# Splitting GpSimd's first injection of a Mamba scan into two halves

**Profiler page.** How to read it: one execution, slowest core, us unless ns; L and a number is a source line. 1 busy time by engine, 2 the same in 40 slices (tenths; PEclk the granted TensorE clock), 3 DMA queues, 4 the chain that set the end, 5 groups by cost and what they waited for, 6 DMA issues and landing times. The chain is left out here.

```text
span 507.2 us, 7096 instructions; the slowest of 8 cores (503.7 to 507.2 us)
## 1 busy us (share of the span) xinstructions
PE 409.4 (81%) x2128; PEld 252.7 (50%) x2128; DVE 417.8 (82%) x823; ACT 347.6 (69%) x598; POOL 340.0 (67%) x203
## 2 busy tenths in 40 slices
PE   8999347777777777777777777788998988998985
PEld 4745324444444444444444444456556866556763
DVE  1747889999999999999999999955677856677843
ACT  2139458888888888888888888951565832535731
POOL 2140199999999999999999999942552324342310
PEclk9699659999999999999999999997998999997999
DMA  8601553443533434434335333001530000030000
GB/s 236 174 1 22 188 146 125 142 130 125 146 125 126 146 126 125 145 125 147 125 124 146 127 124 124 2 0 57 173 83 2 2 1 1 1 85 0 1 1 23
DMA packets 17032, 46.96 MB, mean 93 GB/s; under 512 B 2402, under 2 KB 5140, under 8 KB 16740
## 3 DMA queue, kind: packets, MB, share of 16 engines
q1 hardware_dynamic: 16532, 46.11, 29.1%
q0 software_dynamic: 176, 0.33, 0.4%
q10 hardware_dynamic: 288, 0.08, 0.1%
HBM read 44.11 MB, written 0.57 MB: 88 GB/s over the span
## 5 line engine op out<-in xcount | busy, mean ns | idle before, releaser
L1442 POOL TENSOR_TENSOR arena<-arena 128x1712 f32<-128x1712 f32 x64 | 249.1, 3893 | 29.6 <-DVE arena L1138 29.6
L1183 DVE TENSOR_TENSOR_SCAN arena<-ps,arena 128x580 f32<-128x580 f32 x128 | 181.4, 1417 | 0.1
L866 ACT ACTIVATE ps<-arena 128x1024 f32<-128x1024 f32 x128 | 143.3, 1119 | 39.0 <-DVE arena L1183 34.6
L567 PE MATMUL ps<-ident,arena 128*128 128x128 f32 x512 | 83.2, 285 | 67.4 <-DVE arena L1183 52.4
L574 PE MATMUL ps<-arena,ident 128*128 128x512 f32 x256 | 131.9, 598 | 0.5 <-ACT arena L876 0.5
L567 PEld LDWEIGHTS ps<-ident,arena 128*128 128x128 f32 x512 | 54.7, 142 | 131.1 <-DVE arena L1183 105.4
L876 ACT ACTIVATE arena<-ps,arena 128x256 f32<-128x256 f32 x256 | 104.8, 459 | 1.1 <-PE ps L567 0.8
L1174 DVE SCALAR_TENSOR_TENSOR arena<-ps,arena 128x444 f32<-128x444 f32 x128 | 76.7, 599 | 2.7 <-issue 2.7
L1493 POOL TENSOR_TENSOR arena<-arena 128x512 f32<-128x512 f32 x18 | 18.7, 1041 | 38.6 <-DVE arena L1309 38.6
L1165 DVE TENSOR_TENSOR arena<-ps,arena 128x168 f32<-128x168 f32 x128 | 41.8, 329 | 0.0
L574 PEld LDWEIGHTS ps<-arena,ident 128*128 128x128 f32 x256 | 39.0, 192 | 1.2 <-ACT arena L876 1.2
(11 more groups left out here) (196 smaller groups left out, 567.7 us busy)
## 6 DMA issues: line engine op xcount, KB each, us to landing
arena<-b_rows SPq DMA_DIRECT2D x64, 512.0 KB, 3.8
arena<-c_rows SPq DMA_DIRECT2D x8, 272.0 KB, 5.1
arena<-arena SPq DMA_DIRECT2D x4, 512.0 KB, 5.6
first_weights<-in_k_tables SPq DMA_DIRECT2D x1, 1280.0 KB
arena<-in_k_tables SPq DMA_DIRECT2D x1, 1280.0 KB
first_weights<-in_ffn_wqkv SPq DMA_DIRECT2D x1, 768.0 KB
arena<-in_ffn_wqkv SPq DMA_DIRECT2D x1, 768.0 KB
xT<-in_x SPq DMA_DIRECT2D x2, 256.0 KB, 3.6
```

The source lines that it names most:

```text
L567: mm = pe.transpose(bank[:, b * DI + m * P:b * DI + (m + 1) * P], hst[G % STATES][:, m, tokens], ident[:])
L866: act.activation(decay(m), steps[:, m, :], ACT.Exp, scale=A[:, m, G:G + 1]).then_inc(s["da_ok"], 1)
L1183: dve.tensor_tensor_scan(hst[G % STATES][:, m, :], decay(m)[:, WARM:], dBu[G % 3][:, m, WARM:], start[:, G % 2, m:m + 1], ALU.mult, ALU.ad ...
L1442: pool.tensor_tensor(dBu[G % 3][:, :, EARLY:], du[:, :, EARLY:], row, ALU.mult).then_inc(s["dbp_ok"], 1)
```

**Timings so far.**

| what | value |
|---|---|
| time, median of 3 runs | 510.38 us (509.68 to 519.97) |
| time of the profiled execution | 508.96 us |
| its span, slowest core (7) | 507.2 us |
| spans of the 8 cores | 503.7 to 507.2 us |
| GpSimd, L1442 (inject), 64 instructions | 249.1 us busy, mean 3893 ns |
| GpSimd, L1452 (upright outputs), 64 | 34.7 us busy, mean 544 ns |
| VectorE, L1183 (scan), 128 | 181.4 us busy, mean 1417 ns |
| VectorE, L1174 (reduce), 128 | 76.7 us busy, mean 599 ns, 2.7 us idle before them |
| VectorE, L1165 (early), 128 | 41.8 us busy, mean 329 ns |
| busy in the 130 us from 200 to 330 us | GpSimd 130.00, VectorE 129.58, ScalarE 115.66, TensorE 99.80 us |

**Task.**

```python
u = silu(causal_conv(xn @ W_in_x) + conv_b)
delta = softplus(dt_r @ W_dt + b_dt)
A = -exp(A_log)

def step(h, inputs):
    d_t, B_t, C_t, u_t = inputs
    dA = exp(d_t[:, :, None] * A)
    h = h * dA + (d_t * u_t)[:, :, None] * B_t[:, None, :]
    y_t = einsum('bdn,bn->bd', h, C_t)
    return (h, y_t)
```

**Patch.** State 0 is injected by two instructions, one for each half; the first waits for half 0 of `du` only. All counts on `dbp_ok` rise by one from there on: `reduce(0, m)` waits for `m + 1`, `reduce(G, m)` for `G + 2`, and the loads of B rows for one more as well.

```diff
-                sp.wait_ge(s["dbp_ok"], G - ROWS_B + 1)
+                sp.wait_ge(s["dbp_ok"], G - ROWS_B + 2)
                 b_load(G)
...
-                dve.wait_ge(s["dbp_ok"], G + 1)
+                dve.wait_ge(s["dbp_ok"], G + 2 if G else m + 1)
...
-            pool.wait_ge(s["du_ok"], HALVES)
-            for G in range(2):
-                inject(G)
+            def inject_half(m):
+
+                pool.tensor_tensor(dBu[0][:, m, EARLY:], du[:, m, EARLY:], B_row[0][:, EARLY:], ALU.mult)\
+                    .then_inc(s["dbp_ok"], 1)
+
+            pool.wait_ge(b_in[0], 16)
+            for m in range(HALVES):
+                pool.wait_ge(s["du_ok"], m + 1)
+                inject_half(m)
+            inject(1)
             pool.wait_ge(s["y_acc"], 1)
             inject(2)
```

**Outcome.** New time over old: 0.9965, so close to no change.

| | before | after |
|---|---|---|
| median of all 15 runs of each | 510.38 us | 509.65 us |
| ratio of after to before | | 0.9965, 95% interval 0.9948 to 0.9982 |
| profiled execution, its time | 508.96 us | 507.01 us |
| its span, slowest core | 507.2 us (core 7) | 505.2 us (core 1) |

The medians hold all runs; in 7 of the 15 of after and 6 of the 15 of before the cores of one die or of both ran at a lower clock (516.7 to 521.4 us), and the ratio leaves those out, as do the medians of the rest, 508.3 us after and 510.1 before. By the ratio the kernel is 0.0035 x 510 = 1.8 us faster (0.9 to 2.7).

What follows compares the result with a forecast made beforehand. GpSimd's unbroken injections were taken to bound the scan loop; its chain loses 3.80 us and gains 1.99, 1.8 less. From 510.0 that gives 508.2, from the median 510.38 508.6; predicted 508.4 us, range 507.0 to 510.3.

Steps and rivals of the forecast that it cites:

- What bounds: Scan loop: GpSimd injects without a break from 61.09 to 329.79 us, and the loop's end follows it.
- VectorE's wait of 2.39 us before its first reduce: Loop start: VectorE could gain up to 2.39 us here, but then meets the later injections sooner.
- The price of the instruction: GpSimd's injection: about 2.11 ns an element and 0.18 us fixed, so 856 elements take 1.99 us.
- Half 0 before half 1: Ahead of the loop: GpSimd writes half 0 from about 57 to 59 us, before half 1 of du at about 61.
- No disturbance between the engines: GpSimd's half beside VectorE's step sizes for half 1: the rows show no sign that the two disturb each other.
- the 511.5 us: Opposite case: disturbance above 1.8 us delays du of half 1, kernel takes about 511.5 us; no chance of its own given.
- The sum: Whole kernel: 510.0 less 1.8 gives 508.2, from the median 510.38 it gives 508.6; predicted 508.4 us.
- The prediction's 1.81: GpSimd's chain at the first injection: loses 3.80 us and gains 1.99, given as 1.8 us less at the loop's end.

**Why the prediction was right, and which of its steps failed.**

The forecast was 508.4 us, 1.8 us less than before, in a range of 507.0 to 510.3. The median of all 15 runs was 509.65 us, and the ratio to the kernel before 0.9965 (0.9948 to 0.9982), 1.8 us less. The main cause of the measured gain: GpSimd's 64 injections of the scan, with its products for the outputs between them, are one chain without a gap, and the change moves half of the first injection ahead of its start. VectorE's last state starts 0.1 us after that chain ends, on all eight cores with the change and on six before. In the stretch from VectorE's first step size to its last reduce that is 1.61 us in the mean of the eight cores (281.27 to 279.66).

- **What bounds.** The prediction took GpSimd's chain, not VectorE's wait of 2.39 us before its first reduce, as what arrives at the end. It took that wait as one for GpSimd, and rightly, though the row names `issue` as its end: GpSimd's first injection ended at 61.09 + 3.80 = 64.89 us, 0.09 before the reduce. That GpSimd's chain bounds held on six cores before and on all eight with the change. With both halves begun late, VectorE's first reduce still came 1.8 us sooner, and the time did not change (ratio 0.9999, 0.9979 to 1.0019; stretch 281.41 us), as VectorE waited 1.41 us for GpSimd one state later. With the early half kept but the first reduce made to wait for both halves, it started 0.62 us later and the stretch moved by 0.05 us, on the five cores of eight where nothing else lengthened VectorE's work. What the prediction did not say is how narrow this is: on core 7 of before GpSimd took 4.219 us a state and VectorE 4.192, so VectorE makes up only 0.03 us a state. On two cores of before it had not caught up at the last state (0.43 and 0.46 us behind the injection), so there VectorE's own work set the end.
- **The price of the instruction.** 1.99 us was worked out for 856 elements from 3.80 us for 1712 and 0.47 for 136; measured were 1.99 to 2.00. Two halves take 3.95 us together, so splitting costs 0.15 us when nothing else is gained, which stood at the end of the loop with both halves late: 0.14 us above before.
- **Half 0 before half 1.** It was expected from about 57.3 us, when the B row should have landed, 1.5 us after VectorE had started the step sizes of half 1 (L1119, at 55.77 on that core). With the change it started 0.25 to 1.92 us after that point: on four cores of eight the B row was there when half 0 of `du` was ready, and on four GpSimd waited for it. Why the row lands at different times stays open. It always ended before half 1 was asked for, so it was wholly off the chain.
- **No disturbance between the engines: this step failed.** The prediction said that the rows show no sign of it, since both engines run side by side through the loop. They do, but there each of VectorE's instructions takes one of its inputs from PSUM (the tiles `ps,arena` in its rows). The tail scan ahead of the loop has both inputs in SBUF (`epsv,arena`), and it ended 0.94 us after GpSimd's half wherever the two overlapped. An addition of the step sizes with one input in PSUM (L1124) took 0.75 us beside GpSimd's half as without it. No run moved the input of one and the same instruction, so that the place of the inputs decides is read from these rows and not tested by itself. The scan took 1.29 us instead of 1.08 on six cores, 1.49 on one and 2.13 on one. On that last core the stretch fell by 0.8 us only (281.19 to 280.42). With GpSimd's half pushed onto the scan on all cores, the scan took 2.31 us and the stretch 280.59 us, 1.07 longer than with the change alone; with the half cut to 400 of 856 tokens the scan was back at 1.08 us. So the collision took 0.2 us of the gain on most cores and can take over 1 us of it where the row is late. It was not the 1.8 us and more that would have turned the sign; the 511.5 us that the prediction gave for that case had no working, and even the kernel with the forced overlap was at 0.9987 of before (0.9964 to 1.0009).
- **The Trainium skill's rule.** The Trainium skill's page "SBUF — State Buffer", section "Who interferes with whom", states that a VectorE instruction with two SBUF inputs contends with a GpSimd instruction that reads SBUF. Its section "SBUF: two separate sides" states that whichever of the two starts first holds the shared port pair for its whole length while the other fully blocks. The traces here agree on both sides: the scan's end came 0.94 us after GpSimd's, and GpSimd's half, when VectorE's L1119 (two SBUF inputs) was first, took 2.82 us instead of 2.00, its end 1.85 us after that of L1119.
- **The sum.** On core 0 GpSimd's first three states were injected 5.32 + 11.34 = 16.66 us after L1119 of half 1 before, and 7.42 + 7.59 = 15.01 us after it with the change: 1.65 us sooner. The prediction's 1.81 less the 0.21 of the collision gives 1.60. At the end of the loop it was 281.27 (mean of the eight cores of before) less 279.52 (mean of the six cores of the changed kernel whose scan took 1.29 us), 1.75 us, and 0.06 less without the two cores of before where VectorE set the end (mean of the other six 281.21). The prediction's size was right within 0.2 us though it left out the collision, which is in part luck: the collision's size depends on when a B row lands.

**What to carry to other kernels.**

When two engines alternate with little slack, ask which of them has a chain without a gap up to the last hand-over, and count only what leaves that chain: an earlier start of the other engine is given back at the next hand-over. Then compare the two times a round, here 4.22 and 4.19 us: their difference, times the rounds, is about all the delay that the faster engine can make up. Before work is moved beside another engine's, look at where each operand lies, not at whether the two engines overlap elsewhere; here VectorE's additions with one input in PSUM took 0.62 and 0.75 us with GpSimd's half beside them and without it, while a scan with both inputs in SBUF ended 0.94 us after GpSimd's half. The slack of a moved piece has two ends: here a row that let the piece start up to 1.7 us late changed no wait on GpSimd's chain itself, but moved the piece onto VectorE's scan, which the chain's next half waits for.

**What the runs showed of the hardware.**

- Where GpSimd's multiply (all operands in SBUF) came first, VectorE's scan with two SBUF inputs, 1.08 us alone, ended 0.93 to 0.95 us after GpSimd's end, on all eight cores of three kernels. Where VectorE's scalar-tensor-tensor over 1024 elements came first, GpSimd's 2.00 us multiply ended 1.84 to 1.86 us after it. So the later one ended 0.15 us sooner than if its whole own time had followed the other's end.
- GpSimd's hold by L1119 was 0.82 us for 856 elements and for 400 (2.82 against 2.00, 1.85 against 1.03): for these two lengths it did not depend on the instruction that waits.
- The first load of a B row (512 KB) was issued at 46.6 to 49.7 us on the eight cores of the changed kernel. On the four cores that waited for it, GpSimd started 6.9 to 7.4 us after the issue; on the other four the row was there by 6.6 us. GpSimd started its early half from 0.25 us (row there already) to 1.92 us after L1119 of half 1; four cores of eight waited for the row in the changed kernel, and three in the one with the short half.
- In the loop of before, on core 7 from state 3 to 32, GpSimd's chain took 4.219 us a state and VectorE's 4.192, both without a pause. A lag of 0.94 us of VectorE behind GpSimd was gone by state 32, and lags of 2.2 and 2.3 us on two other cores were still 0.4 and 0.5 us at state 63.
